# Self-attention output: high probabilities times both value halves in one matmul, with the two products kept apart

### Which function is being tuned?

```python
def _L0_attn_ref(x, Wq, bq, Wk, bk, Wv, bv):
    ...
    scores = jnp.einsum('bgkqd,bkld->bgkql', q, k) * SCALE
    causal = jnp.tril(jnp.ones((T, T), dtype=bool))
    scores = jnp.where(causal, scores, jnp.float32(-jnp.inf))
    w = jax.nn.softmax(scores, axis=-1)
    out = jnp.einsum('bgkql,bkld->bgkqd', w, v)
    ...
x = x + _L0_attn_ref(_layernorm(x, axis=-1), ...)
x = x + _L0_xattn_ref(_layernorm(x, axis=-1), ctx_1024, ctx_1024, 0, mask_SxS2_ff0)
x = x + _L0_ffn_ref(_layernorm(x, axis=-1), ...)
```

### Which lines change?

For the first 56 pairs (`n < JOINT`), and in all output slots but the first, the two matmuls of the high probabilities become one of 65 columns: the value tile holds low values, high values and the ones in that order, and the slots stand 65 columns apart instead of 33. The product with the low values lands in 32 columns of its own. ScalarE copies it to SBUF (`low_out`), VectorE adds the high product to it and multiplies by the reciprocal. The wider slots fill the bank, so the transposed row maxima move to the bank of the cross-attention's output, with waits to match. The last 8 pairs are computed as before.

```diff
@@ -591,7 +591,7 @@
 
     bank = t.bank
     S_BANK, PROJ_BANK, T_BANK, O_BANK, XO_BANK = 0, 2, 4, 6, 7
-    MAX_COL = 264
+    O_WIDTH, MAX_COL = 2 * D + 1, 264
 
     S_OF, T_OF = (0, 0, 1, 0, 1), (0, 1, 0, 1, 1)
     XS_OF, XT_OF = 1, 0
@@ -669,6 +671,7 @@
     NW = UNITS * CT // 2
     FROM = -6
     X_LAG = NP + 4
+    JOINT = NS - 2 * PAIRS
     M1, M2, M3, M4, M5, M6, M7 = range(7)
     TO = NS + 4
     LATE_X = NX * (B - 1)
@@ -1131,7 +1134,7 @@
         nc.gpsimd.affine_select(out=t.mask_kq[:, :], in_=t.mask_kq[:, :], compare_op=ALU.is_ge, fill=NEG, base=0,
                                 pattern=[[1, P]], channel_multiplier=-1).then_inc(selected, 1)
 
-        nc.gpsimd.memset(t.v_parts[:, :, :, :, D:D + 1], 1.0).then_inc(selected, 1)
+        nc.gpsimd.memset(t.v_parts[:, :, :, :, 2 * D:2 * D + 1], 1.0).then_inc(selected, 1)
 
         pool.wait_ge(selected, 5)
         nc.gpsimd.memset(t.k_rows[96:97, :, :, :], 1.0).then_inc(selected, 1)
@@ -1273,8 +1276,10 @@
             pe.wait_ge(rows_maxed, 4 * (m + 1))
             if m >= 1:
                 pe.wait_ge(max_out, m)
-                pe.wait_ge(o_read, 2 * m - 1)
-            nc.tensor.transpose(bank[O_BANK][0:PAIRS * QT, MAX_COL:MAX_COL + P],
+            y = crossed(2 * m - 2 - X_LAG, 2 * m)
+            if y is not None:
+                pe.wait_ge(x_read, y + 1)
+            nc.tensor.transpose(bank[XO_BANK][0:PAIRS * QT, MAX_COL:MAX_COL + P],
                                 row_max[:, 2 * half:2 * half + 2, :, :].rearrange("p j a q -> p (j a q)"),
                                 t.ident[:, :]).then_inc(max_turned, 1)
 
@@ -1302,24 +1307,27 @@
             if j == 0:
                 pe.wait_ge(v_low, u + 1)
             pe.wait_ge(p_low, CHUNKS * (n + 1))
-            pe.wait_ge(max_out, min(n // 2 + (n % 2), NS // 2 - 1) + 1)
             if n >= 1:
                 pe.wait_ge(o_read, n)
             for qt in range(QT):
                 for hh in range(2):
-                    col = (D + 1) * (2 * qt + hh)
+                    slot, joint = 2 * qt + hh, n < JOINT and qt + hh > 0
+                    col = (O_WIDTH if n < JOINT else D + 1) * slot
                     for kt in range(qt + 1):
                         k, at = t_place(hh, kt, qt)
                         high = p_h[:, n % 2, k, at:at + P]
                         low = p_l[:, n % 2, k, at:at + P]
                         v = t.v_parts[:, u % 2, kt, j, :]
                         out = bank[O_BANK]
-                        nc.tensor.matmul(out[:, col:col + D + 1], high, v[:, 0:D + 1],
-                                         start=(kt == 0), stop=False)
-                        nc.tensor.matmul(out[:, col:col + D], high, v[:, D + 1:2 * D + 1],
-                                         start=False, stop=False)
-                        mm = nc.tensor.matmul(out[:, col:col + D + 1], low, v[:, 0:D + 1],
-                                              start=False, stop=(kt == qt))
+                        if not joint:
+                            nc.tensor.matmul(out[:, col:col + D + 1], high, v[:, D:2 * D + 1],
+                                             start=(kt == 0), stop=False)
+                            nc.tensor.matmul(out[:, col:col + D], high, v[:, 0:D], start=False, stop=False)
+                        else:
+                            nc.tensor.matmul(out[:, col - D:col + D + 1], high, v[:, 0:2 * D + 1],
+                                             start=(kt == 0), stop=(kt == qt), skip_group_check=True)
+                        mm = nc.tensor.matmul(out[:, col:col + D + 1], low, v[:, D:2 * D + 1],
+                                              start=False, stop=(kt == qt), skip_group_check=joint)
             mm.then_inc(o_done, 1)
 
         def x_score(x, dst, turned):
@@ -1401,6 +1409,7 @@
                 if k == 3 and y is not None:
                     if y >= 1:
                         pe.wait_ge(x_read, y)
+                    pe.wait_ge(max_out, min(s // 2 + 1, NS // 2))
                     x_weigh(y, XO_BANK, px_h, px_l)
                 if k == 4 and 1 <= s <= NS:
                     weigh(s - 1)
@@ -1501,7 +1510,7 @@
             act.wait_ge(v_out, u + 1)
             if u >= 2:
                 act.wait_ge(o_done, PAIRS * (u - 1))
-            nc.scalar.activation(t.v_parts[:, u % 2, :, :, 0:D],
+            nc.scalar.activation(t.v_parts[:, u % 2, :, :, D:2 * D],
                                  proj32[:, 1, :].rearrange("p (q j d) -> p q j d", q=QT, d=D), ACT.Copy)\
                 .then_inc(v_high, 1)
 
@@ -1510,7 +1519,7 @@
             act.wait_ge(max_turned, m + 1)
             if m >= 2:
                 act.wait_ge(max_stacked[half], 16 * (m // 2))
-            nc.scalar.activation(neg_max[:, half, :], bank[O_BANK][0:PAIRS * QT, MAX_COL:MAX_COL + P],
+            nc.scalar.activation(neg_max[:, half, :], bank[XO_BANK][0:PAIRS * QT, MAX_COL:MAX_COL + P],
                                  ACT.Copy, scale=-1.0).then_inc(max_out, 1)
 
         def exps(f):
@@ -1527,6 +1536,14 @@
                 act.wait_ge(o_done, n - 1)
             nc.scalar.activation(p_h[:, n % 2, k, :], p32[:, f % 3, :], ACT.Copy).then_inc(p_high, 1)
 
+        def low_out(n):
+            low = bank[O_BANK][:, D + 1:D + 1 + O_WIDTH * (2 * QT - 1)].rearrange("p (s d) -> p s d", d=O_WIDTH)
+            act.wait_ge(o_done, n + 1)
+            if n >= 2:
+                act.wait_ge(o_added, n - 1)
+            nc.scalar.activation(o32[:, n % 2, :, :, :].rearrange("p q a d -> p (q a) d")[:, 1:2 * QT, :],
+                                 low[:, :, 0:D], ACT.Copy).then_inc(o_copied, 1)
+
         def x_exps(x, e):
             act.wait_ge(x_shifted, x + 1)
             nc.scalar.activation(e, e, ACT.Exp).then_inc(x_exp, 1)
@@ -1540,6 +1557,8 @@
             late = None
             for k in range(CHUNKS):
                 f = 5 * s + k - 3
+                if k == 0 and 0 <= s - 2 < JOINT:
+                    low_out(s - 2)
                 if 0 <= f < CHUNKS * NS:
                     exps(f)
                 if k == 1 and s % 2 == 0 and 0 <= s < NS:
@@ -1732,9 +1751,9 @@
 
         def v_low_part(u):
             dve.wait_ge(v_high, u + 1)
-            nc.vector.tensor_tensor(t.v_parts[:, u % 2, :, :, D + 1:2 * D + 1],
+            nc.vector.tensor_tensor(t.v_parts[:, u % 2, :, :, 0:D],
                                     proj32[:, 1, :].rearrange("p (q j d) -> p q j d", q=QT, d=D),
-                                    t.v_parts[:, u % 2, :, :, 0:D], ALU.subtract).then_inc(v_low, 1)
+                                    t.v_parts[:, u % 2, :, :, D:2 * D], ALU.subtract).then_inc(v_low, 1)
 
         def maximum(n, k):
             dve.wait_ge(scored, CHUNKS * n + k + 1)
@@ -1757,14 +1776,28 @@
 
         def pair_out(n):
             dve.wait_ge(o_done, n + 1)
-            out = bank[O_BANK][:, 0:(D + 1) * 2 * QT].rearrange("p (s d) -> p s d", d=D + 1)
-            nc.vector.reciprocal(r_sum[:, n % 2, :], out[:, :, D]).then_inc(o_recip, 1)
+            slots, width = 2 * QT, O_WIDTH if n < JOINT else D + 1
+            high = t.ps[:, O_BANK:O_BANK + 2, :].rearrange("p a n -> p (a n)")[:, 0:width * slots]\
+                .rearrange("p (s d) -> p s d", d=width)
+            out = o32[:, n % 2, :, :, :].rearrange("p q a d -> p (q a) d")
+            if n < JOINT:
+                dve.wait_ge(o_copied, n + 1)
+            nc.vector.reciprocal(r_sum[:, n % 2, :], high[:, :, D]).then_inc(o_recip, 1)
+            if n < JOINT:
+                nc.vector.tensor_tensor(out[:, 1:slots, :], high[:, 1:slots, 0:D], out[:, 1:slots, :], ALU.add)\
+                    .then_inc(o_joined, 1)
+                dve.wait_ge(o_recip, n + 1)
+                nc.vector.tensor_scalar(out[:, 0, :], high[:, 0, 0:D], r_sum[:, n % 2, 0:1], None, ALU.mult)\
+                    .then_inc(o_joined, 1)
+                dve.wait_ge(o_joined, 2 * n + 2)
+                shares = r_sum[:, n % 2, 1:slots].unsqueeze(2).broadcast_to([P, slots - 1, D])
+                nc.vector.tensor_tensor(out[:, 1:slots, :], out[:, 1:slots, :], shares, ALU.mult).then_inc(o_read, 1)
+                return
             dve.wait_ge(o_recip, n + 1)
             if n >= 2:
                 dve.wait_ge(o_added, n - 1)
-            nc.vector.tensor_tensor(o32[:, n % 2, :, :, :].rearrange("p q a d -> p (q a) d"), out[:, :, 0:D],
-                                    r_sum[:, n % 2, :].unsqueeze(2).broadcast_to([P, 2 * QT, D]), ALU.mult)\
-                .then_inc(o_read, 1)
+            nc.vector.tensor_tensor(out, high[:, :, 0:D], r_sum[:, n % 2, :].unsqueeze(2).broadcast_to([P, slots, D]),
+                                    ALU.mult).then_inc(o_read, 1)
 
         def x_soft(x, src, s):
             s = s.rearrange("p (a t) -> p a t", t=TC)
```

More of the change, by code:

```diff
@@ L646, in attention @@
     o_recip = sem("o_recip")
+    o_joined = sem("o_joined")
+    o_copied = sem("o_copied")
     o_read = sem("o_read")
```

### Where does the old version spend its time?

How to read it: one execution, slowest core, us unless ns; L and a number is a source line. 1 busy time by engine, 2 the same in 40 slices (tenths; PEclk the granted TensorE clock), 3 DMA queues, 4 the chain that set the end, 5 groups by cost and what they waited for, 6 DMA issues and landing times.

```text
span 2595.4 us, 48461 instructions
## 1 busy us (share of the span) xinstructions
PE 2448.5 (94%) x17800; PEld 1347.4 (52%) x17800; DVE 1768.3 (68%) x2984; ACT 1646.6 (63%) x3006; POOL 1526.2 (59%) x1367
## 2 busy tenths in 40 slices
PE   7999999999985568999999999999999999999999
PEld 4667777777664454444444444444444444444444
DVE  6656777767777866777777777777777897645311
ACT  4566666666666557777777777877777786545100
POOL 2556677777769576777777777777776343212100
PEclk9999999999997679999999999999999999999999
DMA  6353443333332311222222222222323844333231
GB/s 219 90 161 94 121 129 118 111 115 101 91 95 85 98 57 45 91 92 90 90 82 82 90 86 86 93 87 91 93 78 106 276 130 147 107 91 109 69 111 74
DMA packets 224827, 271.09 MB, mean 104 GB/s; under 512 B 36560, under 2 KB 147664, under 8 KB 224592
## 3 DMA queue, kind: packets, MB, share of 16 engines
q1 hardware_dynamic: 224592, 268.00, 32.9%
HBM read 192.94 MB, written 73.40 MB: 103 GB/s over the span
## 4 chain that ended last, share of the span: by engine, by line
PE 53%; POOL 3%; issue 2%; DVE 1%; ACT 1%; DMA 0%; DVEq 0%; ACTq 0%; POOLq 0%
PE ps L2196 31%; PE ps L2229 22%; POOL q_rows L533 1%; POOL p L514 1%; POOL xn L2103 1%; POOL xT L503 0%; DMA h_parts<-xn 0%; DVE p L482 0%; POOL x_row L2109 0%; DVE ps L482 0%; ACT q_rows L529 0%; DVE xT L497 0%; ACT w_l L472 0%; ACT xn L2290 0%; POOL k_rows L533 0%
## 5 line engine op out<-in xcount | busy, mean ns | idle before, releaser
L482 DVE TENSOR_TENSOR ps<-ps,w_l 128x512 f32<-128x512 f32 x672 | 444.7, 694 | 245.9 <-ACT w_l L472 166.5
L1044 POOL TENSOR_TENSOR arena<-p,arena 128x512 f16<-128x512 f32 x320 | 371.1, 1168 | 218.2 <-ACT arena L1528 217.5
L503 POOL TENSOR_TENSOR xT<-xT,nat 128x512 f32<-128x512 f32 x162 | 206.6, 1275 | 452.5 <-DVE xT L497 452.5
L472 ACT ACTIVATE w_l<-proj 128x512 f32<-128x512 int32 x672 | 400.9, 622 | 67.8 <-DVE ps L482 52.1
L1520 ACT ACTIVATE p<-ps 128x512 f32<-128x512 f32 x320 | 191.2, 597 | 256.5 <-PE ps L1296 251.5
L1741 DVE TENSOR_REDUCE block_max<-ps 128x4 f32<-128x512 f32 x320 | 219.1, 688 | 167.8 <-PE ps L1267 165.2
L469 ACT ACTIVATE ps<-proj,small 128x512 f32<-128x512 int32 x336 | 218.1, 682 | 166.0 <-DVE xT L497 164.8
L2196 PE MATMUL ps<-arena,q_rows 128*128 128x512 f16 x1344 | 296.4, 380 | 5.4 <-DVE x_row L2378 3.8
L2458 DVE SCALAR_TENSOR_TENSOR arena<-ps,arena 128x1024 f32<-128x1024 f32 x70 | 85.2, 1221 | 211.4 <-PE ps L2229 208.5
L1237 PE MATMUL ps<-xT,w_h 128*128 128x512 f16 x720 | 217.9, 385 | 1.5 <-DVE xT L1695 1.5
L2196 PEld LDWEIGHTS ps<-arena,q_rows 128*128 128x128 f16 x1344 | 131.6, 98 | 165.9 <-issue 7.6
(11 more groups left out here) (255 smaller groups left out, 5929.6 us busy)
## 6 DMA issues: line engine op xcount, KB each, us to landing
proj<-in_codes SPq DMA_DIRECT2D x168, 256.0 KB, 2.9
nat<-in_scales SPq DMA_DIRECT2D x336, 128.0 KB, 2.9
h_parts<-xn SPq DMA_DIRECT2D x112, 256.0 KB, 2.3
nat_parts<-nat SPq DMA_DIRECT2D x48, 256.0 KB, 2.0
q_rows<-nat_parts SPq DMA_DIRECT2D x96, 128.0 KB, 2.7
w_l<-h_parts SPq DMA_DIRECT2D x21, 448.0 KB, 4.1
x_unit<-in_x SPq DMA_DIRECT2D x64, 128.0 KB, 2.7
x<-x_unit SPq DMA_DIRECT2D x64, 128.0 KB, 2.3
```

The costliest lines, as they stand in the source:

```text
L472: op = self.nc.scalar.activation(out, self.t.codes[:, t % 2, :], ACT.Copy, scale=slope, bias=intercept)
L482: self.nc.vector.tensor_tensor(other if n == self.LUT - 2 else held, held, other, ALU.max).then_inc(self.lut, 1)
L503: self.nc.gpsimd.tensor_tensor(self.quarter(t), self.quarter(t), self.t.scales[:, t % 2, :], ALU.mult)\
L1044: nc.gpsimd.tensor_tensor(p_l[:, n % 2, k, :], p32[:, f % 3, :], p_h[:, n % 2, k, :], ALU.subtract).then_inc(p_low, 1)
```

### How long did it take before?

| | |
|---|---|
| time, median of 3 runs | 2607.57 us (2604.19 to 2608.82) |
| profiled execution: time | 2597.22 us |
| profiled execution: span | 2595.4 us |
| TensorE busy | 2448.5 us, 94%, 17800 matmuls, 17800 weight loads |
| VectorE busy | 1768.3 us, 68% |
| ScalarE busy | 1646.6 us, 63% |
| GpSimd busy | 1526.2 us, 59% |
| mean granted TensorE clock | 0.972 |
| TensorE's share of the chain that ended last | 53% |

### Did it help?

About level: a run takes 0.30% less time than it did.

| | before | after |
|---|---|---|
| time, median of 20 runs | 2604.89 us (2599.42 to 2611.74) | 2596.52 us (2591.30 to 2602.88) |
| ratio, with its 95% interval | | 0.9970 (0.9962 to 0.9978) |
| profiled execution: time / span | 2597.22 / 2595.4 us | 2602.88 / 2601.1 us |
| matmuls in the trace | 17800 | 16736 |
| VectorE busy | 1768.3 us | 1798.7 us |

The change made the kernel 0.3% faster: by the ratio 0.0030 x 2604.89 = 7.8 us (5.7 to 9.9), where 2589 us, some 19 us less, had been forecast. The time lies inside the range of 2580 to 2600 us, but the gain is less than half of the forecast one.

What follows compares the result with a forecast made beforehand. TensorE was taken to bound the kernel inside attention. From 2607.6 us, 21 us saved on matmuls and 3 us given back for VectorE's lateness made about 2589 us, range 2580 to 2600.

Steps and rivals of the forecast that it cites:

- That TensorE bounds the kernel there: In two 25 us stretches inside attention TensorE, busy for 24.66 and 24.06 us, was taken to set the time.
- The saving of 21 us from 1064 matmuls: Weighing, 19 of 20 blocks per pair: 76 to 56 ns each, saving 21 us, nearly all on the path.
- ScalarE's copy fits into its idle time: Copy of about 0.4 us, some 22 us over 56 pairs, fits ScalarE's idle 1.02 us just behind the weighing.
- VectorE's added work is beside TensorE, for 3 us: Add and small multiply, 30 us over 56 pairs, run beside TensorE; lateness holding it at the scores costs 3 us.
- The way to the other side: VectorE already sets the steps' pace, its 30 us reach the path: about 2617 us; chance of slower 0.04.
- The row maxima in another bank, put at next to nothing: Moving the transposed row maxima to another bank was claimed to change next to nothing.

### Why the prediction had the direction and missed the size

The kernel became 7.8 us faster by the ratio of 0.9970 (0.9962 to 0.9978; medians 2604.89 and 2596.52 us), where 2589 us, some 19 us faster, was forecast (the sum given for it, 2607.6 - 21 + 3, is 2589.6).

**Main cause of the measured outcome.** The merged matmul saves about 18 us, and VectorE's added work gives some 8 us of it back, by making the values late. In every fourth step (one of about 12 us, in which one pair is weighed) VectorE adds the bias of a value projection, behind dividing out the pair. The pair now takes two wide passes and a narrow one instead of one wide pass, and the last is up to 1.38 us long. ScalarE takes its work in order and waits for the values (over 60 to 760 us of the profiled executions 2.2 us in all before, 9.4 us after), its high parts of the probabilities come late, GpSimd's low parts too, and TensorE waits for them ahead of the next weighing (3.4 us in all before, 5.9 after, 1.6 with the bias ahead of the pair). Four measurements carry this, each as a ratio to its own runs of the kernel before:

| what the kernel had | ratio | 95% interval |
|---|---|---|
| the merged matmul alone | 0.9933 | 0.9921 to 0.9945 |
| and ScalarE's copy | 0.9941 | 0.9929 to 0.9954 |
| and VectorE's work: the change | 0.9970 | 0.9962 to 0.9978 |
| the change, value bias ahead of the pair | 0.9935 | 0.9922 to 0.9949 |

VectorE's work costs 0.9970 - 0.9941 = 0.0029, 7.6 us; taking the value bias ahead of it brings the time to 0.9935. How much the kernel before would gain by the same exchange was not run.

The traces put the loss into the steps with a value projection. One such step and the one behind it, from the start of one weighing to the start of the next (us, one execution each):

| what the kernel had | with a value projection | the step behind it |
|---|---|---|
| before | 11.74 | 12.42 |
| the added work, as many matmuls as before | 11.84 | 12.46 |
| the merged matmul alone | 11.41 | 12.05 |
| and ScalarE's copy | 11.41 | 12.05 |
| and VectorE's work: the change | 12.63 | 12.06 |
| the change, sum of the two products kept in PSUM | 11.81 | 12.05 |
| the change, value bias ahead of the pair | 11.37 | 12.05 |

The step behind it is 0.36 us shorter in the changed kernel, which is the whole saving of the merged matmul; the step with the value projection is 0.89 us longer. 12.63 - 11.41 = 1.22 us is the price of VectorE's work there, 0.82 us of it the stretched multiply. In the other such steps from 300 to 740 us that price is 0.2 to 1.2 us, leaving out three in which TensorE also waits for a transfer; the steps without a value projection differ by 0.1 us at most.

**That TensorE bounds the kernel there: right.** With the merged matmul alone the kernel was 17.5 us faster.

**The saving of 21 us from 1064 matmuls: right in the records, slightly less in the time.** A pair's weighing went from 1.52 to 1.14 us, 0.38 x 56 = 21 us, at the price forecast for a block of keys: with 3 matmuls of 25.3 ns in the first, 19 blocks share 1.06 us, 56 ns each. The Trainium skill, page "TensorE: Matmul & The Clock Gate", section "Wait — 56ns, not 53.3ns?", states a start-to-start floor of about 25 ns however narrow a matmul is; the trace agrees, with 1.52 / 60 = 25.3 ns for 32 and 33 columns. Of the 21 us, the merged matmul alone brought 17.5 (14.3 to 20.6). Where the other 3 or 4 us stay was not settled. A candidate is TensorE's waits for transfers at the borders between batches. Those for turned rows (the input, transposed) are 2.7 and 4.1 us in the two traces without the merged matmul and 7.3 to 9.6 us in the five with it and the same order of the DMA queue (8.3 in the changed kernel). At one border (TensorE's timeline, before and after):

```profile
...
361.49 0.38 PE L1230 MATMUL ps<-xT,w_h 128*128 128x256 f16 x2 [0.71 <-DMA xT<-xT_parts]
...
```

```profile
...
363.49 0.38 PE L1233 MATMUL ps<-xT,w_h 128*128 128x256 f16 x2 [3.25 <-DMA xT<-xT_parts]
...
```

and over the 25 us that hold it, the granted clock fell from 1.00 to 0.93 (that is, part of the stretch at 1.2 instead of 2.4 GHz):

```profile
...
350.00:375.00 25.00, 23.33 (x327) 18.85 (x325) 17.72 (x37) 15.20 (x29) 17.09 (x17) 1.00 0.63 196
...
```

```profile
...
350.00:375.00 25.00, 21.75 (x272) 17.69 (x270) 17.48 (x39) 13.86 (x28) 14.97 (x15) 0.93 0.63 194
...
```

Here TensorE came to the rows 0.54 us sooner (360.24 us, not 360.78) and they landed 2.0 us later, so most of the longer wait is the later landing; its reason stays open. This is seen in single executions. When the DMA queue was put in an order that ends this wait (8.3 to 0.3 us), the kernel before gained 9.1 us by itself and the change was worth 10.7 instead of 7.8 us; that 3 us is inside the intervals.

**ScalarE's copy fits into its idle time: right, within the measurement.** It costs 0.9941 - 0.9933 = 0.0008, 2 us, inside the intervals, and the step in the table is 11.41 us with it and without it.

**VectorE's added work is beside TensorE, for 3 us: this step failed.** The prediction said that "some of its lateness will hold TensorE at the scores. I take 3 us off for that". It was 7.6 us, and by another way. Two things were wrong in it:

- The wait was looked for at the divided pair, said to be wanted only a step of 12 us later, and at the scores. The reader that counted was that of the value projection, another piece of work that stands behind the pair in VectorE's order. An average load of 21.5 of 25 us does not show this; the order in which VectorE takes its work does. Some of the price is paid at the scores, as forecast (in the step of 12.63 us TensorE waits there for 0.44 us, in that of 11.74 us for 0.20), but over 60 to 760 us these waits for VectorE are 10.3 us before, 12.2 after, and 12.7 with the value bias ahead of the pair, in a kernel as fast as with the merged matmul alone. Nor is the pair wanted only a step later: GpSimd's addition of it waited for VectorE for 0.2 us before and 7.9 us after (over 60 to 760 us). With the value bias ahead it waited for 11.4 us, so that this wait costs little.
- The last multiply was left at 0.42 us, the length of the one that it replaces, and the narrow one was put at 0.15 us, where it took 0.24. The last one's mean is 0.686 us, with 0.39 at best and 1.38 at worst. The old one read PSUM, the new one reads two tiles in SBUF, and it is long where a GpSimd instruction was already under way: the one of 1.38 us started at 457.17 us, just behind this one (timeline of GpSimd, changed kernel):

```profile
...
457.15 1.15 POOL L1047 TENSOR_TENSOR arena<-p,arena 128x512 f16<-128x512 f32 x1
...
```

It ended at 458.55, 0.25 us after GpSimd's. So did, in the changed kernel, all 35 of the 56 multiplies that started under a GpSimd instruction with over 0.15 us left to run: they ended 0.24 to 0.26 us after it. The other 21 took 0.39 us. With the sum kept in PSUM the same multiply took 0.391 us every time, beside the same GpSimd work. The Trainium skill, page "SBUF — State Buffer", section "Who interferes with whom", says that a VectorE instruction with two SBUF inputs contends with a GpSimd instruction that reads SBUF, and that one with at most one SBUF input, outside the 2-port modes, does not; both traces agree. Keeping the sum in PSUM brought the kernel from 0.9970 to 0.9955 (0.9943 to 0.9967), so by the medians the stretch is some 4 us of the 7.6; the intervals overlap, and the size is open.

**The way to the other side: not taken, for the added work alone.** With all of the added work and as many matmuls as before, the kernel took 0.9999 (0.9990 to 1.0007) of before. The slack was there for the old pace; the merged matmul used it up, and so work that measured as free was no longer free. In that kernel the multiply also met GpSimd less, with a mean of 0.452 us, and ScalarE waited for the values for 3.6 us in all (2.2 before, 9.4 in the changed kernel). The 2617 us given for this way are 2607.6 - 21 + 30, so with the whole saving and not with a part of it.

**The row maxima in another bank, put at next to nothing: not measured by itself.** The kernel with the added work and as many matmuls as before holds the move as well, and took 0.9999 of before. At the new pace no run takes it apart: every kernel with the merged matmul has it. TensorE's wait for the transfer of the row maxima was 1.0 us in all before, 3.7 us with the added work alone and 1.3 to 3.8 us in the kernels with the merged matmul (single executions), so a small part of the missing saving may lie here.

### What carries over to other kernels?

When work is added to an engine with slack, list what stands behind it in that engine's order and who waits for each piece, and not only who reads the added result. Each piece wanted early goes ahead of the added work: here that one exchange was worth 9 us beside a saving of 18 us, without any instruction less. And the price of added work cannot be measured alone and then added to that of a saving: both draw on the same slack.

### What did the runs show of the hardware that was not expected?

- A VectorE multiply of 224 columns with both inputs in SBUF took from 0.391 to 1.383 us, and each one that started under a running GpSimd instruction ended about 0.25 us after it; with one input in PSUM 0.390 to 0.393 us over 56 of them.
- A matmul of 65 columns and one of 33 start over 1.14 us for a pair of 41, 27.8 ns on average. If a narrow one still takes 25.3 ns, the wide one takes some 31 ns (an estimate), as one of 66 columns did before: the 32 columns more cost 5 to 6 ns, where a matmul of their own costs 25.
- Another order of the same transfers in the DMA queue, with 1 MB moved behind the last load that TensorE waits for, made the kernel before 9.1 us faster (0.9965, 0.9951 to 0.9978).
